# Pieces of projection and MLP between attention steps: fewer and larger parts, in other steps

## The diff under test

Each list gives the steps of the parts of one kind of piece. `HAT_STEP` is the step of `hat` in self and cross; `LAST_REST` holds the rest of the last self chunk, done in the first cross chunk. `y` and `m` become one part for a piece, `o` two in place of four.

```diff
-PARTS_OF = {"y": 2, "h": 1, "u": 2, "n": 2, "m": 2, "o": 4, "flag": 1}
+PARTS_OF = {"y": 1, "h": 1, "u": 2, "n": 2, "m": 1, "o": 2, "flag": 1}
 REST = [
-    {"y": [5, 5, 8, 8, 11, 11, 14, 14], "h": [21, 23], "u": [26, 28, 30, 32], "n": [38, 40]},
-    {"y": list(range(5, 13)), "h": [17, 18], "m": list(range(19, 27)) + list(range(29, 35)) + [35, 35],
-     "o": [37, 37, 39, 39, 42, 42, 43, 43, 45, 45, 46, 46, 48, 48, 49, 49]},
+    {"y": [5, 8, 12, 16], "h": [21, 23], "u": [26, 29, 36, 39], "n": [42, 48]},
+    {"y": [5, 8, 11, 13], "h": [17, 18], "m": [20, 21, 23, 26, 28, 30, 32, 34],
+     "o": [37, 39, 42, 43, 45, 46, 48, 49]},
 ]
 
-LAST_REST = {"y": list(range(5, 13)), "h": [18, 19], "u": [22, 23, 24, 25], "n": [30, 31], "flag": [36]}
-HAT_STEP = (16, 13)
+LAST_REST = {"y": [5, 8, 11, 13], "h": [18, 19], "u": [22, 24, 26, 27], "n": [31, 33], "flag": [36]}
+HAT_STEP = (18, 15)
```

## What the kernel has to compute

```python
h = layernorm(x, ln1);  x = x + mha(h, h, sa)          # 16 heads of 16, 2048 keys
h = layernorm(x, ln2);  x = x + mha(h, context, ca)    # 16 heads of 16, 1601 keys
h = layernorm(x, ln3)
x = x + gelu(h @ mlp_w1.T + mlp_b1) @ mlp_w2.T + mlp_b2   # hidden width 1024
# mha: q, k, v projections; p = softmax(q k^T / 4); o = p v; o @ wo.T + bo
```

## Baseline

| | before |
|---|---|
| median of 3 runs | 1661.08 us (1659.64 to 1667.98) |
| the profiled execution: time / span | 1660.54 us / 1658.9 us |
| TensorE busy (share of span) | 1519.9 us (92%) |
| ScalarE busy | 1075.0 us (65%) |
| DVE busy | 578.3 us (35%) |
| exponentials (L683) | 890.7 us busy, 215.1 us idle before them |
| granted TensorE clock, mean | 0.958 |
| granted clock 1413.2 to 1425.2 us | 0.57 |
| granted clock 1530 to 1560 us | 1.00 |

### One profiled run, no edit

How to read it: one execution, slowest core, us unless ns; L and a number is a source line. 1 busy time by engine, 2 the same in 40 slices (tenths; PEclk the granted TensorE clock), 3 DMA queues, 4 the chain that set the end, 5 groups by cost and what they waited for, 6 DMA issues and landing times.

```text
span 1658.9 us, 23990 instructions
## 1 busy us (share of the span) xinstructions
PE 1519.9 (92%) x8222; PEld 663.1 (40%) x8222; DVE 578.3 (35%) x1286; ACT 1075.0 (65%) x1285; POOL 45.3 (3%) x64
## 2 busy tenths in 40 slices
PE   8899999996958999998998999699899999999977
PEld 5567777775422223222322322232233332432334
DVE  2535555557331212421331432243232342134231
ACT  2233333333418998997897899589777777678731
POOL 2100000000110000000000000000000000000000
PEclk9999999998978999998999999799899999899998
DMA  7300000000892000100010254401000000000000
GB/s 229 143 7 7 7 6 6 6 0 4 205 185 58 11 11 13 44 12 12 11 44 16 32 115 63 87 20 45 12 21 14 20 10 10 19 13 0 3 10 13
DMA packets 41129, 64.06 MB, mean 39 GB/s; under 512 B 6292, under 2 KB 25300, under 8 KB 40884
## 3 DMA queue, kind: packets, MB, share of 16 engines
q1 hardware_dynamic: 35480, 40.87, 12.1%
q0 software_dynamic: 5552, 21.89, 3.7%
HBM read 40.85 MB, written 22.02 MB: 38 GB/s over the span
## 4 chain that ended last, share of the span: by engine, by line
PE 77%; ACT 8%; issue 5%; DVE 5%; DMA 3%; ACTq 0%; SPq 0%; DVEq 0%; POOL 0%; POOLq 0%
PE PS L960 24%; PE PS L943 17%; PE PS L762 6%; PE PS L771 5%; ACT PX L683 5%; PE PS L1019 5%; PE PS L1031 4%; PE PS L1002 3%; PE PS L980 2%; PE PS L808 2%; DMA k_parts<-KPARTS 2%; PE PS L734 2%; PE PS L738 1%; PE PS L780 1%; PE PS L783 1%
## 5 line engine op out<-in xcount | busy, mean ns | idle before, releaser
L683 ACT ACTIVATE PX<-PS 128x1024 f32<-128x1024 f32 (+1 forms) x928 | 890.7, 1037 | 215.1 <-PE PS L943 153.3
L960 PE MATMUL PS<-PX,V 128*32 128x512 f32 (+1 forms) x3712 | 504.1, 616 | 11.9 <-issue 6.0
L943 PE MATMUL PS<-QST,stack 50*128 50x512 f32 (+1 forms) x1856 | 382.6, 473 | 46.8 <-issue 21.2
L943 PEld LDWEIGHTS PS<-QST,stack 50*128 50x128 f32 (+1 forms) x1856 | 154.3, 187 | 434.9 <-ACT PX L683 325.7
L960 PEld LDWEIGHTS PS<-PX,V 128*32 128x32 f32 (+1 forms) x3712 | 74.0, 109 | 164.5 <-issue 139.9
L1380 DVE COPY OT<-PS 128x512 f32<-128x512 f32 x32 | 22.1, 692 | 283.2 <-PE PS L960 281.4
L1394 DVE RECIPROCAL REC<-REC 128x256 f32<-128x256 f32 x64 | 112.2, 1753 | 2.2
L762 PE MATMUL PS<-tokF,XT 128*128 128x512 f32 (+1 forms) x256 | 95.5, 527 | 0.6 <-DVE small L1152 0.6
L610 ACT ACTIVATE PR<-PS,small 128x1601 f32<-128x1601 f32 x16 | 25.5, 1596 | 107.5 <-DVE small L1217 107.5
L771 PE MATMUL PS<-tokT,PT 128*128 128x256 f32 (+1 forms) x416 | 93.3, 382 | 0.6 <-DVE CZ L1266 0.6
L771 PEld LDWEIGHTS PS<-tokT,PT 128*128 128x128 f32 (+1 forms) x416 | 78.0, 191 | 10.6 <-issue 0.8
(11 more groups left out here) (132 smaller groups left out, 1146.2 us busy)
## 6 DMA issues: line engine op xcount, KB each, us to landing
QST<-q_parts SPq DMA_DIRECT2D x192, 64.0 KB
q_parts<-PARTS POOLq DMA_DIRECT2D x16, 512.0 KB, 7.2
stack<-k_parts SPq DMA_DIRECT2D x24, 256.0 KB, 10.2
stack<-k_parts SPq DMA_DIRECT2D x24, 200.1 KB, 7.1
k_parts<-KPARTS POOLq DMA_DIRECT2D x8, 512.0 KB, 12.5
v_cross<-V POOLq DMA_DIRECT2D x1, 3328.0 KB, 10.0
V<-v_cross SPq DMA_DIRECT2D x4, 832.0 KB, 11.1
k_parts<-PARTS POOLq DMA_DIRECT2D x6, 512.0 KB, 3.3
```

The lines of the kernel that those rows point to most:

```text
L683: act.activation(PX[0:kr, (2 * t + half) % 4, :, :], PS[0:kr, slot:slot + 2, :], ACT.Exp, scale=SCALE).then_inc(at["exp"], 1)
L943: ins = pe.matmul(PS[0:kr, 2 * (n % LOOK) + jj, :], KST[a][lo:lo + NROW, pair, kt * P:kt * P + kr].bitcast(F32R), QST[lo:lo + NROW, pair, ...
L960: ins = pe.matmul(PS[32 * j:32 * j + 32, 6, :], V[0:kr, kt, g * GH + j, :], PX[0:kr, (2 * t + j // 2) % 4, j % 2, :], start=(kt == 0), sto ...
```

## Measured

Slower: a run takes 1.3% more time than it did.

| | before | changed |
|---|---|---|
| median, 4 runs each | 1661.37 us | 1684.34 us (1680.30 to 1685.51) |
| ratio | | 1.0126 (95%: 1.0094 to 1.0159) |
| the profiled execution: time / span | 1660.54 / 1658.9 us | 1684.44 / 1682.8 us |

What follows compares the result with a forecast made beforehand. The prediction took TensorE to have no slack where the change acts. From 1661 us it took 9 us of gain, then added 19 us for late HC and 2 us for the clock: 1673 us, range 1657 to 1688 us.

Steps and rivals of the forecast that it cites:

- The late HC: In the layer-norm step's chunks, HC drained 3.9 us later makes TensorE idle before the transpositions: 19 us lost.
- The clock: On TensorE, new waits of up to 3 us may set off falls of the granted clock: 2 to 3 us lost.
- The gain: On TensorE, 7 us from about 37 joined pairs, 3 us from filled waits, less about 1 us: 9 us saved.
- spreading: On TensorE, spreading gives back about 1 us of the saving in waits for the exponentials.
- without slack: Where the change acts, TensorE has no slack, so each pair of halves put together saves 0.19 us.
- The filled waits for the copied heads: Where the head group changes, a y piece fills the 0.49 us wait at some seven places: 3 us saved.
- The way to the other side: TensorE catches up in steps waiting for exponentials, joined parts keep 9 us: 1652 us; faster by over 0.5% had 0.14.

## Review

### Why the prediction was right on the direction and mis-sized two terms

The main cause of the 23 us: `hat`, the standardising ahead of the layer norm's transposition (3.8 us of DVE), was put behind the copy of the head sums and ahead of the two reciprocals (3.54 us). DVE works in order, so the first transposed half (HC) leaves PSUM bank 7 3.8 us later (8.96 us after the copy of the sums began, and not 5.14), and TensorE, whose next transposition needs that bank, waits, at times with its clock lowered afterwards. Three runs show it. Moving `hat` alone in the kernel before, with no part joined, gave 1685.25 us. Moving `hat` alone back in the changed kernel gave 1664.16 us. Keeping `hat` and the joined parts and only putting the transposed halves, and the first pieces that need them, later gave 1657.74 us.

Point by point:

- **The late HC, forecast as 19 us.** This was forecast in the right place and nearly in the right size. Expected for each of cross chunks 1 to 3: 1.6 us more ahead of the first transposition and 2.6 us more ahead of the second. Measured: 1.45 us, and 2.87 us where it had been 0.56, so 2.3 us more. For cross chunk 0 2.7 us were expected, and 2.31 us were measured; for the self chunks 1.2 us each, and it was 0.75 to 0.77 us. Over attention TensorE waited 17.5 us for HC and, leaving out the end of the kernel, for `hat`, against 1.7 us before: some 16 us more.
- **The clock, forecast as 2 to 3 us: the first mis-sized term.** I had put it small, since in the kernel before the clock had stayed up after one of three waits of 3.26 us. In the changed kernel all four waits of 2.3 us and more for HC had a low stretch behind them: 0.51 to 0.59 for about 7 us after 2.87 and 2.88 us of waiting, and 0.58 after 2.31 us. Between the changed kernel and the one with the halves later, the group with `hat` and `h` in cross chunk 2 differs by 39.19 - 32.01 = 7.18 us, of which 1.45 + 2.87 = 4.32 us are waits; the other 2.86 us are the low clock. Chunks 1 and 3 give 2.4 and 2.8 us beyond their waits, and chunk 0 gives 2.5 us (33.20 - 28.36 - 2.31). All groups together, the two kernels are 1087.9 - 1059.5 = 28.4 us apart, 17.5 us of it waits. So about 11 us hang on the clock. The Trainium skill ("TensorE: Matmul & The Clock Gate", section "What's actually happening") says that a gate grants the array one of two clocks by how busy it has been of late; by that a wait can be paid for twice, and the trace agrees for these four waits. It doesn't always come so: with `hat` late in the kernel before and nothing joined, the clock read 1.00 for 7 us behind the 2.30 us wait of chunk 0, and 0.76 behind the 2.87 us wait of chunk 1.
- **The gain, forecast as 9 us: the second mis-sized term.** Joining parts did save TensorE's own work: the output projection (L1002) and the line of the query projection and first MLP matrix (L1019) fell from 128.9 to 120.0 us. But with `hat` and the last y piece early and all parts joined, the kernel took 1661.21 us, ratio to before 1.0011 (0.9996 to 1.0025): no gain. With the halves later it was 1657.74 us, ratio 0.9985 (0.9968 to 1.0002), some 3 us and not clear of the noise. What I had put at 1 us for spreading was larger. The scores' busy time rose from 382.6 to 386.8 us in the kernel with the halves later. In its cross chunks 1 to 3, 17 groups of four scores took 0.95 to 1.05 us and not 0.73, in the kernel before 3. They come in steps without a piece, where TensorE is ahead and ScalarE's exponentials set the pace: the scores that began at 1322.14 us took 1.03 us, while ScalarE ran five exponentials without a gap from 1320.67 to 1325.36 us. Two halves in two steps became one whole and one plain step, and the plain step gives part of the time back. So TensorE, which the forecast had without slack, has some in the plain steps that joining makes. That this accounts for the whole of the difference is argued from the rows and was not run by itself, and there is a second candidate: in the profile of the kernel with joined parts and `hat` early the clock fell to 0.56 and 0.76 over 7 us at two chunks' starts, where it stayed at 1.00 in the kernel before. A first MLP piece on the same step as the head sums waits 0.9 us, three times, which I had not seen in the diff: 2.6 us. The wait for GELU grew by 0.9 us.
- **The filled waits for the copied heads, forecast as 3 us**, came out at 3.2 us, but not as forecast, and the match is luck. I had counted a wait of 0.49 us at seven places, three of them in self-attention, where the kernel before has no such wait. The y pieces fill the four waits in cross-attention, 1.9 us together. The other 1.3 us stood at step 26 of chunk 0, where a query projection piece now stands.
- **The way to the other side** was that TensorE makes up for HC's delay in steps that wait for exponentials, at 1652 us. It doesn't: the wait stands at its full length, and the group of each chunk is longer by it.

In numbers, from the first to the last copy of the heads in the profiled executions: 1062.5 us before, less 3.0 us of gain (measured with the halves later, which also takes out the 1.7 us that the kernel before waited for HC), with 17.5 us of waits and 10.9 us that I put to the clock, is the 1087.9 us of the changed kernel, 25 us more. The forecast of 1673 us had the two mis-sized terms on the same side, some 8 us of clock too little and some 6 to 8 us of gain too much; the waits, forecast 3 us too long, took a part of that back.

### What to carry to other kernels

When a piece of a side chain is moved to another step, lay out the helper engine's own order there: what it was free to begin early (here in 2.56 us of idle DVE ahead of the sums) must not land between two things that the main engine is about to ask for. Count a wait of TensorE with the lower clock that can follow it, here 4.3 us of waits and 2.9 us of clock for one chunk. And a saving in TensorE's work need not be a saving in time where ScalarE sets the pace of some steps: 8.6 us less work in the joined parts gave nothing or 3 us, neither clear of the noise, while moving the transposed halves one to three steps later was worth 27 us to the changed kernel.

### What the runs showed of the hardware that was not expected

The length of a wait didn't settle whether the clock fell behind it. In the changed kernel with `hat` alone moved back, three waits of 1.83 us had 1.00, 1.00 and 0.76 granted over the 7 us behind them. In the changed kernel those of 2.31 to 2.88 us had 0.51 to 0.59, but in the kernel before with `hat` alone moved late one of 2.30 us had 1.00 and one of 2.87 us had 0.76. The kernel before had one wait of 3.26 us with 1.00 behind it, and waits of 0.65 us with 1.00; with joined parts and `hat` early, falls to 0.56 and 0.76 stand behind two waits of 0.65 us. These are single executions. The fall also came later than the wait began: TensorE did nothing from 1371.98 to 1374.85 us in the changed kernel, at a granted clock that reads 0.98, and paid when it worked again.
